# Attention scores of two transformer blocks as four 32-row tiles of TensorE, written into four banks, on one Trainium2 core

**Profile.** The page is one execution under the profiler, slowest core; times in us unless marked ns, Lnnn a source line. Parts: engine busy times, 40 slices in busy tenths (PEclk is TensorE's granted clock), DMA queues, the critical chain, the costliest instruction groups (busy, mean ns, idle before and its releaser), DMA issues. The chain is left out here.

```text
span 5937.8 us, 181317 instructions
## 1 busy us (share of the span) xinstructions
PE 5197.5 (88%) x73288; PEld 3237.5 (55%) x73288; DVE 4075.9 (69%) x8121; ACT 3257.5 (55%) x4469; POOL 1997.1 (34%) x1241
## 2 busy tenths in 40 slices
PE   6888898898888879999899889999989899998996
PEld 3444454544545445565566556656655565565564
DVE  4555565655655567777777777777777777777776
ACT  3344453444535446666666566666666566666664
POOL 0011010100101044444444444444444444444443
PEclk9889998999989989999999999999999999999998
DMA  2000000000000021112111211112111211121113
GB/s 97 3 7 5 3 5 3 7 1 7 5 3 7 1 84 44 42 45 62 41 44 45 59 42 41 45 44 60 43 41 45 60 45 43 43 60 44 42 45 80
DMA packets 222734, 214.13 MB, mean 36 GB/s; under 512 B 78011, under 2 KB 190926, under 8 KB 220478
## 3 DMA queue, kind: packets, MB, share of 16 engines
q1 hardware_dynamic: 221886, 202.15, 13.4%
HBM read 67.72 MB, written 18.94 MB: 15 GB/s over the span
## 5 line engine op out<-in xcount | busy, mean ns | idle before, releaser
L1525 POOL TENSOR_TENSOR l_ROT<-l_ROT,l_T 128x1024 f32<-128x1024 f32 x392 | 927.1, 2370 | 748.6 <-DVE l_T L1371 737.3
L1531 POOL TENSOR_TENSOR l_ROT<-l_ROT,l_RN 128x1024 f32<-128x1024 f32 x390 | 734.1, 1904 | 900.1 <-ACT l_RN L1298 900.1
L488 ACT ACTIVATE b_PR<-b_SPO,b_NB 128x128 f32<-128x128 f32 (+3 forms) x1024 | 546.4, 556 | 299.8 <-DVE b_NB L610 289.8
L610 DVE CUSTOM_DVE_ANT_0 b_SPO<-banks,b_BIAS 128x128 f32<-128x128 f32 (+3 forms) x1024 | 496.8, 486 | 308.8 <-PE banks L340 300.7
L1265 ACT ACTIVATE l_VA<-banks 128x1024 f32<-128x1024 f32 x196 | 201.0, 1026 | 668.0 <-PE banks L1092 668.0
L1249 ACT ACT_TABLE_LOAD x437 | 560.7, 1283 | 11.2 <-issue 3.6
L1365 DVE TENSOR_TENSOR l_ROT<-banks,l_ROPE 128x1024 f32<-128x1024 f32 x392 | 479.3, 1223 | 91.6 <-ACT l_SQ L1259 82.7
L1371 DVE TENSOR_TENSOR l_T<-banks,l_ROPE 128x512 f32<-128x512 f32 x784 | 501.4, 681 | 0.0
L1259 ACT ACTIVATE l_SQ<-banks 128x1024 f32<-128x1024 f32 x392 | 401.1, 1024 | 172.0 <-PE banks L1082 101.1
L793 POOL TENSOR_SCALAR b_QM<-b_QF,b_HM 128x512 f32<-128x512 f32 x128 | 88.9, 696 | 1188.9 <-ACT b_QF L480 791.7
L350 PE MATMUL banks<-w_ident,b_PR 128*128 128x128 f32 x2560 | 455.7, 277 | 14.9 <-ACT b_PR L488 14.8
(11 more groups left out here) (195 smaller groups left out, 10225.3 us busy)
## 6 DMA issues: line engine op xcount, KB each, us to landing
l_VB<-l_VA SPq DMA_DIRECT2D x784, 128.0 KB, 2.3
l_XA<-scratch_x_work SPq DMA_DIRECT2D x51, 256.0 KB, 2.8
l_XR<-scratch_x_work SPq DMA_DIRECT2D x49, 256.0 KB, 3.4
scratch_x_work<-l_XO SPq DMA_DIRECT2D x48, 256.0 KB, 3.3
l_WQKV<-in_Wqkv SPq DMA_DIRECT2D x7, 1536.0 KB
l_XL<-l_XRES SPq DMA_DIRECT2D x193, 32.0 KB
l_XL<-l_XRES SPq DMA_DIRECT2D x193, 31.8 KB
b_PT<-scratch_ebrow SPq DMA_DIRECT2D x4, 1024.0 KB, 9.5
```

What stands on the lines that cost most here:

```text
L488: act.activation(PR[u % NS][:, 0:n], SP_[u % NS][:, 0:n], ACT.Exp, bias=NBI[u % NS][:], scale=-1.0)\
L610: ve.tensor_tensor_reduce(out=SP_[u % NS][:, 0:n], in0=SC[u % NS][:, 0:n], in1=bias, scale=-1.0, scalar=3e38, op0=ALU.add, op1=ALU.min, ac ...
L1525: pool.tensor_tensor(x, x, T2[:, i, :], ALU.add).then_inc(done("ad"), 1)
L1531: pool.tensor_tensor(x, x, RN[:, LH * i:LH * i + LH].unsqueeze(2).broadcast_to([128, LH, LD]), ALU.mult).then_inc(done("nr"), 1)
```

**Timings so far.**

| | us |
|---|---|
| time, median of 3 runs | 5935.76 (5930.22 to 5949.98) |
| the profiled execution's own time | 5939.7 |
| its span | 5937.8 |
| TensorE matmul busy | 5197.5 (88%) |
| TensorE weight load busy | 3237.5 (55%) |
| VectorE busy | 4075.9 (69%) |
| ScalarE busy | 3257.5 (55%) |
| GpSimd busy | 1997.1 (34%) |
| score matmuls of the second block's attention (L340), x1024, mean | 0.462 |
| transposes in both attentions (L350), x2560, mean | 0.277 |

**Reference program.**

```python
def _L0_attn_ref(x):
    qkv = x.reshape(B, S, H, hd).transpose(0, 2, 1, 3)
    q = k = v = qkv
    w = jnp.einsum('bhqd,bhkd->bhqk', q, k) / jnp.sqrt(jnp.asarray(hd, x.dtype))
    causal = jnp.tril(jnp.ones((S, S), dtype=bool))
    w = jnp.where(causal[None, None, :, :], w, mask_value)
    w = jax.nn.softmax(w, axis=-1)
    out = jnp.einsum('bhqk,bhkd->bhqd', w, v)
...
def _L1_attn_ref(x, WQ, bQ, WK, bK, WV, bV, WO, bO, rel_pos_table):
    q = (x @ WQ.T + bQ).reshape(b, t, N_HEADS, D_K).transpose(0, 2, 1, 3)
...
    scores = jnp.einsum('bhqd,bhkd->bhqk', q, k) / jnp.sqrt(jnp.float32(D_K))
    scores = scores + rel_bias.transpose(2, 0, 1)[None]
    scores = jnp.where(causal[None, None], scores, -jnp.inf)
    attn = jax.nn.softmax(scores, axis=-1)
    out = jnp.einsum('bhqk,bhkd->bhqd', attn, v)
    return out.transpose(0, 2, 1, 3).reshape(b, t, d) @ WO.T + bO
```

**Patch.** The units are taken in another order: four heads at once, for each `qt` in turn. `unit(u)` gives the head and tile of a unit. A copy of the queries now keeps one head in each 32-row quarter of the features (heads `i`, `i + 4`, `i + 8`, `i + 12`, renumbered by `ORDER` in the places of V, the selection of the output and the bias), so it takes 4 copies for each attention in place of 16. For each `qt`, TensorE issues four score matmuls on 32 rows each, at four row positions of the array, into the four score banks; they wait until all four banks have been read and signal together. ScalarE does its copies for the four units of `qt` 3 one after the other, and one more buffer of transposed probabilities is held (`NPT` 6); to make room, `EB` and `CBT` move into other buffers, and `GATE` loses an unused row. The maxima, exponentials, transposes and values are as many as before, with the same shapes.

```diff
+ORDER = [h + 4 * side for h in range(GH // 4) for side in range(4)]
...
-    HM = sb("HM", [128, GH])
+    HM = sb("HM", [128, GH // 4])
...
-    NPT = 5
+    NPT = 6
...
+    EB = OG[0:GH].rearrange("p g n -> p (g n)")[:, 0:640]
...
-        add(a, [("st", TT), ("mv", TT), ("sd", 1), ("rd", 1), ("xn", TT), ("xt", 1), ("ht", 1), ("qm", GH),
+        add(a, [("st", TT), ("mv", TT), ("sd", 1), ("rd", 1), ("xn", TT), ("xt", 1), ("ht", 1), ("qm", GH // 4),
...
+    def unit(u):
+
+        four, rest = divmod(u, 4 * TT)
+        qt, side = divmod(rest, 4)
+        return 4 * four + side, qt
+
     def copied(eng, a, it, u):
 
-        h, qt = divmod(u, TT)
+        h, qt = unit(u)
+        four, side = divmod(h, 4)
         if qt == TT - 1:
             wait(eng, a + "ptd", it, h + 1)
         else:
-            wait(eng, a + "ptc", it, (TT - 1) * h + (qt + 1))
+            wait(eng, a + "ptc", it, 4 * (TT - 1) * four + (4 * qt + side + 1))
...
-            def score(u):
-                h, qt = divmod(u, TT)
+            def four_scores(u):
+                h, qt = unit(u)
                 n = 128 * (qt + 1)
                 if qt == 0:
-                    wait(pe, a + "qm", it, h + 1)
+                    wait(pe, a + "qm", it, h // 4 + 1)
                     if h == 0 and which:
                         wait(pe, a + "qkc", it, 2)
 
                 if u >= NS:
-                    wait(pe, a + "mx", it, u + 1 - NS)
-                elif u == 1 and which == 0:
-
-                    before(pe, "a1_bo", it, 1)
-                elif u == 3:
+                    wait(pe, a + "mx", it, u)
+                else:
+                    if which == 0:
+
+                        before(pe, "a1_bo", it, 1)
                     wait(pe, a + "vp", it, TT)
-                pe.matmul(SC[u % NS][:, 0:n], QM[h % 2][:, 128 * qt:128 * qt + 128], key[:, 0:n],
-                          start=True, stop=True).then_inc(done(a + "sc"), 1)
+                alone(pe)
+                for side in range(4):
+                    rows = slice(32 * side, 32 * side + 32)
+                    last = pe.matmul(SC[side][:, 0:n], QM[h // 4 % 2][rows, 128 * qt:128 * qt + 128], key[rows, 0:n],
+                                     start=True, stop=True, tile_position=(32 * side, 0))
+                last.then_inc(done(a + "sc"), 4)
...
-                    copied(pe, a, it, (g + 1) * HPG * TT - 2)
+                    copied(pe, a, it, (g + 1) * HPG * TT - 3)
...
             for u in range(UN + LT):
-                if u < UN:
-                    score(u)
+                if u < UN and u % 4 == 0:
+                    four_scores(u)
...
             for u in range(UN + LC):
-                if u >= LC and u % TT == (LC - 1) % TT:
+                if u >= LC and unit(u - LC)[1] == TT - 1:
                     copy_probabilities(act, lambda out, x: act.activation(out, x, ACT.Copy), a, it, u - LC)
...
-                if u >= LC and u % TT != (LC - 1) % TT:
+                if u >= LC and unit(u - LC)[1] != TT - 1:
                     copy_probabilities(ve, ve.tensor_copy, a, it, u - LC)
...
-        def masked(it, a, which, heads):
+        def masked(it, a, which, fours):
 
             q = QF if which else HT
-            for h in heads:
-                if h == 0:
+            for i in fours:
+                if i == 0:
                     wait(pool, a + "qkc" if which else a + "ht", it, 1)
 
-                if h >= 2:
-                    wait(pool, a + "sc", it, TT * (h - 1))
+                if i >= 2:
+                    wait(pool, a + "sc", it, 4 * TT * (i - 1))
                 alone(pool)
-                pool.tensor_scalar(QM[h % 2][:], q[:], HM[:, h:h + 1], 0.0, ALU.mult, ALU.add).then_inc(done(a + "qm"), 1)
+                pool.tensor_scalar(QM[i % 2][:], q[:], HM[:, i:i + 1], 0.0, ALU.mult, ALU.add).then_inc(done(a + "qm"), 1)
...
-            masked(it, "a0_", 0, range(2, GH))
-            masked(it, "a1_", 1, range(GH))
+            masked(it, "a0_", 0, range(2, GH // 4))
+            masked(it, "a1_", 1, range(GH // 4))
...
-    head_col = PADD * (p // GD) + p % GD
+    place_of = np.argsort(ORDER)
+    head_col = PADD * place_of[p // GD] + p % GD
...
-    c["hmask"] = np.where(p[:, None] // GD == np.arange(GH)[None], np.float32(GD ** -0.5), np.float32(0))
+    c["hmask"] = np.where(p[:, None] // GD % (GH // 4) == np.arange(GH // 4)[None], np.float32(GD ** -0.5), np.float32(0))
...
-    for h in range(GH):
-        g, j = divmod(h, HPG)
+    for n, h in enumerate(ORDER):
+        g, j = divmod(n, HPG)
...
-    a["relT"] = v["L1_attn_rel_pos_table"][255:511][::-1].T
+    a["relT"] = v["L1_attn_rel_pos_table"][255:511][::-1].T[ORDER]
```

More of the change, by code:

```diff
@@ L70, in blocks @@
     MODT = sb("MODT", [128, 2, 6, NB])
-    GATE = sb("GATE", [128, ROWS, NB, D])
-    EB = sb("EB", [GH, 640])
+    GATE = sb("GATE", [128, ROWS - 1, NB, D])
     BIAS1 = sb("BIAS1", [128, GH, SEQ])
     BIAS0 = sb("BIAS0", [128, SEQ])
-    HM = sb("HM", [128, GH])
+    HM = sb("HM", [128, GH // 4])
     WV = [sb(f"WV{i}", [128, SEQ]) for i in range(2)]
@@ L141, in blocks @@
     CB = sb("CB", [128, TT, 3, E], BF16)
-    CBT = sb("CBT", [96, SEQ], BF16)
     SG = [PT[0][:, i, :] for i in range(2)]
@@ L147, in blocks @@
     YT = PT[1][:, 2, :]
+    CBT = PT[1][0:96, 3, 0:SEQ // 2].bitcast(BF16)
     P = [psum[:, i, :] for i in range(8)]
@@ L255, in sync_program @@
         sp.wait_ge(s_eb, 3)
-        sp.dma_start(dr["ebrow"], EB[:]).then_inc(s_mw, 16)
+        sp.dma_start(dr["ebrow"], EB).then_inc(s_mw, 16)
         sp.wait_ge(s_mw, 32)
@@ L262, in sync_program @@
             sp.dma_start(PT[i][:], src).then_inc(s_bl, 16)
-        sp.dma_start(GATE[:].rearrange("p r b d -> p (r b d)"),
-                     dr["rows"].rearrange("(o r) b d -> o (r b d)", o=1).broadcast_to([128, ROWS * NB * D])).then_inc(s_gl, 16)
+        for at, row, n in ((0, 0, 3), (3, 4, 2)):
+            sp.dma_start(GATE[:, at:at + n].rearrange("p r b d -> p (r b d)"),
+                         dr["rows"][row:row + n].rearrange("(o r) b d -> o (r b d)", o=1).broadcast_to([128, n * NB * D]))\
+                .then_inc(s_gl, 16)
         with sp.Fori(0, nbatch) as b:
@@ L417, in weight @@
                     wait(pe, "m_cbt", it, 1)
-                pe.matmul(P[6], SELC[:, e, :], CBT[:], start=True, stop=True).then_inc(done("m_c"), 1)
+                pe.matmul(P[6], SELC[:, e, :], CBT, start=True, stop=True).then_inc(done("m_c"), 1)
             def down(e):
@@ L521, in experts @@
                     wait(act, "m_ct", it, 1)
-                    act.activation(CBT[:], P[1].bitcast(BF16)[0:96, 0:SEQ], ACT.Copy).then_inc(done("m_cbt"), 1)
+                    act.activation(CBT, P[1].bitcast(BF16)[0:96, 0:SEQ], ACT.Copy).then_inc(done("m_cbt"), 1)
             wait(act, "m_dn", it, EP + 1)
@@ L762, in vector_program @@
             ve.tensor_copy(BIAS1[:, h, :], P[6 + h % 2]).then_inc(s_bf, 1)
-        ve.wait_ge(s_gl, 16)
+        ve.wait_ge(s_gl, 32)
         ve.wait_ge(s_bf, GH)
@@ L798, in gpsimd_program @@
         masked(0, "a0_", 0, range(2))
-        pool.wait_ge(s_gl, 16)
+        pool.wait_ge(s_gl, 32)
         with pool.Fori(0, nbatch) as it:
-            masked(it, "a0_", 0, range(2, GH))
-            masked(it, "a1_", 1, range(GH))
+            masked(it, "a0_", 0, range(2, GH // 4))
+            masked(it, "a1_", 1, range(GH // 4))
             masked(it + 1, "a0_", 0, range(2))
@@ L806, in gpsimd_program @@
             alone(pool)
-            pool.tensor_tensor(TMP[:], XN[:], gate(4, it), ALU.mult).then_inc(done("f_gm"), 1)
+            pool.tensor_tensor(TMP[:], XN[:], gate(3, it), ALU.mult).then_inc(done("f_gm"), 1)
             wait(pool, "f_gm", it, 1)
             alone(pool)
-            pool.tensor_tensor(TMP2[:], TMP[:], gate(5, it), ALU.add).then_inc(done("f_h"), 1)
+            pool.tensor_tensor(TMP2[:], TMP[:], gate(4, it), ALU.add).then_inc(done("f_h"), 1)
     s_split = sem("split_steps")
```

**Predicted.** TensorE was taken to bound the attention before, the exchange of score banks after. Groups +1.0 us, first quad +1.0 and drain +0.4 gave +2.4 us for each of 16 attentions, +38 us: 5970 us, range 5880 to 6050.

**Outcome.** Run time went up by 3.4%.

| | before | after |
|---|---|---|
| time, median, us | 5938.62 (5930.22 to 5949.98) | 6140.77 (6133.14 to 6143.39) |
| span of the profiled execution, us | 5937.8 | 6136.4 |
| mean granted clock of TensorE, share of full speed | 0.945 | 0.904 |

The change made the kernel slower: the ratio of the times is 1.0337, with a 95% interval of 1.0316 to 1.0358, or 202 us more. These are lines of the page of the changed kernel: the span; busy time, its share and count for TensorE; the busy share and the granted clock of TensorE, in tenths, in 40 slices; and the transposes of both attentions (count, busy us, mean ns).

What follows compares the result with a forecast made beforehand.

Steps and rivals of the forecast that it cites:

- TensorE bounds the attention before: Attention before the change: TensorE stays covered with matmuls, scores about 11 us of a 16.63 us group of four heads.
- Four 32-row tiles run together, 1.07 us for 512 columns: Score matmuls: four 32-row tiles taken as equally concurrent, at 1.07, 0.85, 0.64 and 0.43 us per quad.
- TensorE's need: TensorE's work in the attention after the change: some 9 us per group of four heads.
- The list of waits: VectorE's waits per quad, for handover, matmuls and return: 1.5, 1.3, 1.1 and 0.9 us, less one copy.
- The exchange of banks: Four score banks read before the next scores: bounds afterwards, about 14.3 us per group with VectorE's work, 16.4 with values between.
- VectorE's own work: VectorE in the attention: 10.6 us per group, 2.65 per head, taken as the 3.32 less its wait.
- Start, first group and drain of an attention: Ends of each attention: first quad waiting for all of V 1.0 us, first group 15.0 against 13.3, longer drain 0.4.
- the three groups with values: Groups where the previous group's values (3.0 us) stand between the quads: 16.4 us against 16.63 before.

**Why the prediction missed.**

The prediction was a small loss, 5970 us in a range of 5880 to 6050; the change cost 202 us and came to 6141.

The main cause of the outcome is two losses, which together are about three quarters of it and which the forecast left out. One is a wait of VectorE for the buffers of transposed probabilities, the other the fall of TensorE's clock. Two changes to the kernel measure them: eight buffers of transposed probabilities in place of six, and idle matmuls, whose results nobody reads, ahead of two of the four quads of a group, at places where TensorE waits for VectorE anyway. With both, the clock was at 1.00 in the groups, and the same quads cost 0.87% (0.55 to 1.18) over the kernel before and not 3.37% (3.16 to 3.58). Eight buffers alone brought 3.37% down to 1.15%, the idle matmuls alone to 2.43%; the two overlap, and each is worth more where the other is still there. The last quarter is, by the trace, the exchange of the four score banks, for which VectorE waits, and the later start of an attention.

Point by point:

- **TensorE bounds the attention before: right.** It was busy for all of a 16.63 us group at a clock of 1.00, and VectorE and ScalarE were not.
- **Four 32-row tiles run together, 1.07 us for 512 columns: right at full clock.** They took 1.14 us there, against 1.02 for one tile over 128 rows, so four cost 1.14 in place of 4.08. TensorE's need was still put too low, at some 9 us per group: with both losses away it was busy 14.11 us, some 12 without the two idle matmuls. It bounded nothing there, so this did not move the time. In the changed kernel the same quad took 2.09 us, because the clock was at half.
- **Nothing was said of the clock: the first step that failed.** Every duration of the sum was taken from rows at a clock of 1.00. After the change the clock was 0.75 to 0.78 in a group of 20.35 us; in the group read in the timeline it fell after some 2 us with little work for TensorE, which waited 0.79 us for an exponential and then 1.25 us for VectorE to read the four banks, and the quads and transposes behind it then ran at 1.2 GHz in place of 2.4. Held at 1.00 by idle matmuls, a group took 18.54 us. The Trainium skill's page "TensorE: Matmul & The Clock Gate", in "Part 1: The HAM clock gate", says that the throttled state is the default and that activity releases it. The trace agrees as far as the clock fell with the idle time that the change made (0.78 where TensorE was busy 15.58 of 20.34 us, 1.00 where it was busy for all of 16.63); the next point has a kernel that does not agree, and there the measurement decides.
- **Rows in use count, not busy time alone.** With the scores issued one at a time over 32 rows, TensorE was 100% busy and the clock stayed at 0.50: 38.3 us per group, 7205 us in all. The same instructions over 128 rows had 1.00, 17.07 us and 5947 us. So a score over 32 rows, issued by itself, did not hold the clock that a score over 128 rows held. In the kernel before only 8 of the 128 rows of a masked query tile held anything but zeros, at a clock of 1.00, so it was the rows addressed (or the row position, which changed with them) and not the values in them. Whether four such tiles together count as one or as four was not tried, so how much of the lower clock of the quads comes from their rows and how much from the idle time stays open.
- **The list of waits left out the transposed probabilities: the second step that failed, and the larger in the whole time.** Four heads are now turned over at once, so two groups of four are alive while the values of the first are multiplied. Six buffers hold one and a half; the copy for the third head of the new group waits until all four value steps are done, 2.68 us in the row of the timeline. The condition `h >= NPT` in `copy_probabilities` says so. At full clock it costs 18.54 - 17.00 = 1.5 us of a group.
- **The same stall cost almost nothing where the scores came one by one.** In the new order with six buffers and 128-row scores VectorE waited as long behind the values (2.81 us), and the kernel was only 0.18% slower than before (0.06 to 0.30). With quads, the next four scores wait until VectorE has read all four banks, so any halt of VectorE halts all. That the four-bank wait turns it into lost time is read from these two kernels together and was not tried by itself.
- **The exchange of banks: right in kind, a little too small in size.** The forecast had 16.4 us for a group with values, where 17.0 was measured with the two other losses away, and +38 us in all, where 0.87% of 5939 us is 52. Up to 0.3 of the 0.6 us can be the idle matmuls' own, as a group with eight buffers and none of them took 16.70 us. The waits in front of the 384- and 512-column quads, sized at 1.3 and 1.5 us less a copy of up to 0.5, were 1.01 and 1.06. One of the waits is of another kind than forecast: ScalarE's 512-column copies for the last three heads wait for transposes that stand behind the next quad in TensorE's order, and VectorE then waits 0.80 us for an exponential ahead of its 256-column maxima. In sum the waits were not larger than forecast: 17.00 less 11.71 us of work is 5.3, and 16.4 less 10.6 is 5.8.
- **VectorE's own work: the term that was too small.** It was put at 10.6 us per group, 2.65 per head, "the 3.32 less its wait". That takes off 0.67 us, ScalarE's wait; VectorE's own is 0.59, which gives 2.73 per head and 10.9 per group. Measured, it was busy 11.35 us in a group before and 11.71 with both losses away. The 1.1 us more than covers the 0.6 us that the group was longer.
- **Start, first group and drain of an attention: sized too large, which hid part of the other error.** They were put at 1.0 + 1.7 + 0.4 = 3.1 us, and the three groups with values at a gain of 0.2 us each. With both losses away the stretches between attentions, which hold the start and the first group, grew by 1.9 us; the two full groups lost 0.4 us each and the last gap, with the drain, 0.2. That is 2.9 us per attention where the forecast had 2.4, closer than its parts. In the changed kernel the stretches between attentions grew by 4.7.

The Trainium skill's page "TensorEngine Tiling (Array Packing)", under "PSUM Bottleneck", says that tiling speeds TensorE up but not the reading of PSUM. The trace agrees: VectorE was busy 11.35 us in a group before and 11.46 after, so the concurrent scores took nothing off its work.

**What to carry to other kernels.**

When a change takes work from an engine with a clock that falls when it idles, price the rows on the path at both clocks: here the stretches at half clock added 1.8 us to a group of 18.5. Before heads (or tiles) are taken several at a time, count for every ring of buffers how many are alive at once, and look for any wait that was hidden while tiles came one by one: with a wait for all four banks each one is paid in full. Ask first how much work the engine behind the faster one has: 11.35 of 16.63 us here, so at most 5.3 us of a group could be won, and with both losses away VectorE still waited 5.3 us, which took all of it.

**What the runs showed of the hardware.**

- A stream of score matmuls over 32 rows each, one at a time, with 128-row transposes between them, left TensorE at half clock (0.50) though it was busy all of the time; the same stream over 128 rows ran at 1.00. Time of the kernel 7205 against 5947 us.
- Four 32-row matmuls of 128x512 float32 into four banks took 1.14 us together at full clock, one over 128 rows 1.02 us; at half clock the quad took 2.09 us.
- One idle matmul of 512 columns over 128 rows ahead of two of the four quads held the clock at 1.00 in groups of 17.00 us, where without them, with the same eight buffers, two successive groups had 0.90 and 0.82. With six buffers it held it in one of the two groups shown (18.54 us at 1.00, 19.08 us at 0.91).
